# A decoder layer in float32 parts: the expert stage unrolled, its order on TensorE changed, routing weights by DMA, weight split moved

### Which function is being tuned?

```python
N, NE, C, E, S = 6, 8, 2, 256, 2
for j in range(C):                     # two rounds over the same weights
    gate = xt @ Wg[j] + bg[j]          # 8 logits a token
    w = softmax(where(in_top6, gate, -inf))
    h = xt @ Wup[n] + bup[n]           # 6 routed experts, all computed
    h = silu(h @ Wsw[n] + bsw[n]) * h
    eo = h @ Wdn[n] + bdn[n]
    out = sum_n w[:, n] * eo[n]
    sh = xt @ Wsu + bsu                # 2 shared experts, not weighted
    out += (silu(sh @ Wsa + bsa) * sh) @ Wsd + bsd
    xt = res + out                     # res: the stage's own input
x = layernorm(x + xt)
```

### What was edited?

The three engine loops over sequences are gone: eight chunks c = 2i + j are written out. The selector product is gone. Instead ScalarE copies the transposed routing weights to a row tile, a DMA writes six rows to DRAM, and six DMAs read one row each, repeated over 128 partitions, into three buffers that VectorE multiplies by. TensorE's order is new: gate and first up product share their walk over k; the second unit's up product is halved around the first switch product; the wt transpose stands after the third unit's first up half. At a change of sequence the gate and first up product of the next chunk stand ahead of the last down product; at a change of round the last down product goes bank by bank with the bias. x parts are loaded for each k as the last up product lets go of them. The ranks take fewer operations. In the first chunk ScalarE makes the high part of every weight piece and GpSimd the low part (VectorE for the first seven pieces), from four staging buffers. Residual rows and the final norms use four buffers.

```diff
-    STAGES = 2
+    STAGES = TT
...
+        ORDER = [("gate", 0), ("h0", 0), ("h1", 0), ("h0", 1), ("z0", 0), ("z1", 0), ("h1", 1), ("z0", 1), ("z1", 1)]
+        for u in range(2, UNITS):
+            ORDER += [("h0", u), *((("wt", u),) if u == SH else ()), ("h1", u), ("z0", u), ("z1", u)]
+        SLOT = {key: n for n, key in enumerate(ORDER)}
...
+            def write_weights(c):
+                apart(sp, s_wt, 2 * c + 1, s_passed["sp"])
+                sp.dma_start(wb_dram, w_rows[24:24 + N, :]).then_inc(s_wbout, 16)
+                apart(sp, s_wbout, 16 * c + 16, s_passed["sp"])
+            def read_weights(c, e):
+                if e >= WB:
+                    apart(sp, s_hw, ET * (c * N + e - WB + 1), s_passed["sp"])
+                sp.dma_start(wb[:, e % WB, :], wb_dram[e:e + 1, :].to_broadcast([P, S])).then_inc(s_wb[e % WB], 16)
...
+            WEIGHTS_AT = {19: (0, 1, 2), 24: (3,), 29: (4,), 34: (5,)}
             for n, (_, src, k) in enumerate(pieces):
                 if n == STAGES:
-                    sp.dma_start(h[32:64, 1, :], io["b_out"]).then_inc(s_bout, 16)
+                    sp.dma_start(h[:, 1, :], io["b_out"]).then_inc(s_bout, 16)
                 if n >= STAGES:
                     wait_split(sp, n - STAGES + 1)
                 sp.dma_start(piece(n), src).then_inc(s_staged[n % STAGES], 16)
+                if n in WEIGHTS_AT:
+                    if 0 in WEIGHTS_AT[n]:
+                        write_weights(0)
+                    for e in WEIGHTS_AT[n]:
+                        read_weights(0, e)
             wait_split(sp, len(pieces))
-
...
+            for i in range(B):
+                if i:
+                    write_weights(C * i)
+                    for e in range(WB):
+                        read_weights(C * i, e)
+                    store(i - 1)
+                    for e in range(WB, N):
+                        read_weights(C * i, e)
+                    load_res(i)
+                c = C * i + 1
+                write_weights(c)
+                for e in range(N):
+                    read_weights(c, e)
+                if i < B - 1:
+                    for k in range(KT):
+                        if k < KT - 1:
+                            apart(sp, s_xdone, (KT - 1) * i + k + 1, s_passed["sp"])
                         else:
+                            apart(sp, s_slot, filled(c, ("h1", LASTU)), s_passed["sp"])
+                        for part in range(2):
+                            sp.dma_start(xt[part][:, k, :].bitcast(F32),
+                                         x2t_dram[part, i, :, k, :].bitcast(F32)).then_inc(s_xload[k], 16)
...
+            for n in range(FIRST, len(pieces)):
+                dst = pieces[n][0]
+                pool.wait_ge(s_hi, n + 1)
+                pool.tensor_tensor(dst[1], piece(n), dst[0].bitcast(F32), ALU.subtract).then_inc(s_lo, 1)
...
+            def split_hi(n):
+                for n in range(split[0], min(n, len(pieces))):
+                    act.wait_ge(s_staged[n % STAGES], 16 * (n // STAGES + 1))
+                    act.activation(pieces[n][0][0], piece(n), ACT.Copy).then_inc(s_hi, 1)
+                    split[0] = n + 1
+            split_hi(FIRST)
...
+            for c in range(B * C):
+                i, j = divmod(c, C)
+                act.wait_ge(s_slot, filled(c, ("gate", 0)))
+                act.activation(gate_t, bank(c, ("gate", 0))[0:16, :], ACT.Copy).then_inc(s_gatecopy, 1)
+                for u in range(UNITS):
+                    for m in range(ET):
+                        act.wait_ge(s_slot, filled(c, (f"h{m}", u)))
+                        if units(c, u):
+                            act.wait_ge(s_gsplit, ET * units(c, u - 1) + m + 1)
+                        act.activation(h[:, m, :], bank(c, (f"h{m}", u))[:], ACT.Identity,
+                                       bias=b_up[:, u, m:m + 1]).then_inc(s_h, 1)
+                        if u == SH and m == 0:
+                            act.wait_ge(s_slot, filled(c, ("wt", u)))
+                            act.activation(w_rows, bank(c, ("wt", u))[0:32, :], ACT.Copy).then_inc(s_wt, 1)
+                            act.activation(wt[:], bank(c, ("wt", u))[:], ACT.Copy).then_inc(s_wt, 1)
+                    if c == 0:
+                        split_hi(FIRST + 5 * u + 3)
+                    if u == 1:
+                        act.wait_ge(s_dif, c + 1)
+                        act.activation(ex[:], lg[:], ACT.Exp).then_inc(s_exp, 1)
+                    for m in range(ET):
+                        z = bank(c, (f"z{m}", u))
+                        act.wait_ge(s_slot, filled(c, (f"z{m}", u)))
+                        act.activation(z[:], z[:], ACT.Silu, bias=b_sw[:, sw_of(u), m:m + 1]).then_inc(s_silu, 1)
+                    if c == 0:
+                        split_hi(FIRST + 5 * u + 5)
+                if j == 0:
+                    for m in range(KT):
+                        act.wait_ge(s_acc, c * KT + m + 1)
...
+            def gate_and_up(c):
+                i, j = divmod(c, C)
+                free(c, ("gate", 0))
+                free(c, ("h0", 0))
+                for k in range(KT):
+                    if j == 1:
+                        pe.wait_ge(s_xt, i * KT + k + 1)
+                    elif i:
+                        pe.wait_ge(s_xload[k], 16 * 2 * i)
+                    at = (j * KT + k) * 16
+                    for b in range(2):
+                        mm = pe.matmul(bank(c, ("gate", 0))[:], w_gate[:, at:at + P], xt[b][:, k, :],
+                                       start=(k == 0 and b == 0), stop=(k == KT - 1 and b == 1))
+                    if k == KT - 1:
+                        mm.then_inc(s_slot, 1)
+                    if c == 0 and k == 0:
+                        wait_split(pe, need["up", 0])
+                    up_k(c, 0, 0, k)
+                up(c, 0, 1)
+            def last_up(c):
+                for m in range(ET):
+                    free(c, (f"h{m}", LASTU))
+                for k in range(KT):
+                    up_k(c, LASTU, 0, k)
+                    mm = up_k(c, LASTU, 1, k)
+                    if k < KT - 1:
+                        mm.then_inc(s_xdone, 1)
...
-                    def broadcast(u):
-                        free(SLOT["wb", u] - len(ring))
...
+            def last_dn(c):
+                if c % C == 0:
+                    if c == 0:
+                        wait_split(pe, need["dn", LASTU])
+                    for k in range(ET):
+                        pe.wait_ge(s_gsplit, ET * units(c, LASTU) + k + 1)
+                    for m in range(KT):
+                        for k in range(ET):
+                            mm = dn_tile(c, LASTU, k, m)
+                            if m == KT - 1:
+                                mm.then_inc(s_dn, 1)
+                        bias(c, m)
+                else:
+                    dn(c, LASTU, 0)
+                    pe.wait_ge(s_gsplit, ET * units(c, LASTU) + ET)
+                    for m in range(KT):
+                        mm = dn_tile(c, LASTU, ET - 1, m)
+                        if m == KT - 1:
+                            mm.then_inc(s_dn, 1)
+                        bias(c, m)
...
+            begin(0)
+            for c in range(B * C):
+                i, j = divmod(c, C)
+                up(c, 1, 0)
+                sw(c, 0)
+                up(c, 1, 1)
+                dn(c, 0, 0)
+                dn(c, 0, 1)
+                sw(c, 1)
+                for u in range(2, UNITS):
+                    if u == LASTU and j == 1 and i < B - 1:
+                        last_up(c)
+                    else:
+                        up(c, u, 0)
                         if u == SH:
+                            free(c, ("wt", u))
+                            pe.wait_ge(s_gw, c + 1)
                             for t in range(TT):
+                                mm = pe.transpose(bank(c, ("wt", u))[:, t * P:(t + 1) * P], gw[:, t, :],
                                                   ident[:].bitcast(F32))
                             mm.then_inc(s_slot, 1)
+                        up(c, u, 1)
+                    dn(c, u - 1, 0)
+                    if u == LASTU and (j == 0 or i == B - 1):
+                        sw(c, u)
+                        dn(c, u - 1, 1)
+                    else:
+                        dn(c, u - 1, 1)
+                        sw(c, u)
+                if j == 0:
+                    add_x()
+                    last_dn(c)
+                    begin(c + 1)
+                elif i < B - 1:
+                    begin(c + 1)
+                    last_dn(c)
+                else:
+                    last_dn(c)
...
-            def gated(i, j, u):
+            def gated(c, u):
+                n = units(c, u)
                 if u >= SH:
-                    dve.wait_ge(s_slot, filled(i, j, ("wb", u)))
+                    e = u - SH
```

(242 more changed lines are left out.)

370 lines of the change are left out of this document (102 added, 268 removed).

### What does the profiler show before the change?

How to read it: one execution, slowest core, us unless ns; L and a number is a source line. 1 busy time by engine, 2 the same in 40 slices (tenths; PEclk the granted TensorE clock), 3 DMA queues, 4 the chain that set the end, 5 groups by cost and what they waited for, 6 DMA issues and landing times.

```text
span 1534.8 us, 21156 instructions
## 1 busy us (share of the span) xinstructions
PE 1423.7 (93%) x6904; PEld 1140.1 (74%) x6904; DVE 900.1 (59%) x1993; ACT 511.4 (33%) x1142; POOL 225.5 (15%) x242
## 2 busy tenths in 40 slices
PE   7889989888988668999999999999999999999996
PEld 5668767776876557878887887887887887887885
DVE  5766576476577578845555545556454556544555
ACT  2772684285286121222112113122122212112221
POOL 2222123022222069800000000000000000000000
PEclk9999999999999879999999999999999999999998
DMA  7704722750670033200020000011000002000001
GB/s 259 190 19 124 234 69 74 215 137 28 185 213 1 28 96 94 82 0 1 1 85 27 1 1 1 1 69 44 1 0 1 1 1 98 28 0 1 1 0 42
DMA packets 41311, 94.02 MB, mean 61 GB/s; under 512 B 4945, under 2 KB 10833, under 8 KB 38769
## 3 DMA queue, kind: packets, MB, share of 16 engines
q1 hardware_dynamic: 41200, 92.68, 20.1%
HBM read 61.21 MB, written 31.46 MB: 60 GB/s over the span
## 4 chain that ended last, share of the span: by engine, by line
PE 57%; DVE 5%; issue 2%; ACT 1%; DMA 0%; POOL 0%; SPq 0%; DVEq 0%; ACTq 0%; POOLq 0%
PE acc L1326 22%; PE ring L1248 21%; PE ring L1308 11%; PE ring L1347 1%; PE ring L1290 1%; DVE h_hi L1441 1%; PE acc L1375 0%; DVE stats L1513 0%; DVE h_lo L1442 0%; DVE stage L1511 0%; ACT h L1227 0%; DVE g_lo L1463 0%; DVE h L1456 0%; DVE g_hi L1462 0%; PE acc L1336 0%
## 5 line engine op out<-in xcount | busy, mean ns | idle before, releaser
L1235 ACT ACTIVATE ring<-ring,b_sw 128x512 f32<-128x512 f32 x128 | 84.2, 663 | 384.7 <-PE ring L1308 384.6
L1248 PE MATMUL ring<-x_parts_hi,w_up_hi 128*128 128x512 f32 x512 | 201.5, 393 | 0.4 <-issue 0.4
L1248 PE MATMUL ring<-x_parts_hi,w_up_lo 128*128 128x512 f32 x512 | 199.9, 390 | 0.0
L1248 PE MATMUL ring<-x_parts_lo,w_up_hi 128*128 128x512 f32 x512 | 199.7, 390 | 0.0
L1227 ACT ACTIVATE h<-ring,b_up 128x512 f32<-128x512 f32 x128 | 88.2, 690 | 257.2 <-PE ring L1248 229.4
L476 ACT ACTIVATE a_probs<-a_probs,a_ntop 128x512 f32<-128x512 f32 (+3 forms) x256 | 141.1, 555 | 32.2 <-DVE a_ntop L813 22.8
L1450 DVE TENSOR_TENSOR h<-h,ring 128x512 f32<-128x512 f32 x96 | 61.7, 684 | 148.9 <-PE ring L1290 148.9
L809 DVE CUSTOM_DVE_ANT_0 a_probs<-a_s,a_dist 128x512 f32<-128x512 f32 (+3 forms) x256 | 110.3, 487 | 59.3 <-PE a_s L663 51.7
L1441 DVE CAST h_hi<-h 128x512 fp32r<-128x512 f32 x128 | 61.0, 477 | 132.1 <-ACT h L1227 126.4
L1203 POOL TENSOR_SCALAR rstd<-mv 128x1 f32<-128x1 f32 x16 | 4.2, 264 | 867.8 <-DVE mv L1515 867.8
L1456 DVE TENSOR_TENSOR h<-h,ring 128x512 f32<-128x512 f32 x128 | 87.5, 683 | 73.5 <-ACT ring L1235 73.5
(11 more groups left out here) (236 smaller groups left out, 2821.8 us busy)
## 6 DMA issues: line engine op xcount, KB each, us to landing
qk_parts<-a_nat SPq DMA_DIRECT2D x32, 512.0 KB, 3.2
a_stack_q<-qk_parts SPq DMA_DIRECT2D x48, 256.0 KB, 5.0
a_stack_k<-qk_parts SPq DMA_DIRECT2D x48, 256.0 KB, 6.4
a_probs_t<-in_xt SPq DMA_DIRECT2D x4, 1024.0 KB, 4.8
a_x<-in_x SPq DMA_DIRECT2D x4, 1024.0 KB, 8.4
x_rows<-a_x SPq DMA_DIRECT2D x16, 256.0 KB, 6.1
stage<-x_rows SPq DMA_DIRECT2D x14, 256.0 KB, 2.8
out_rows<-stage SPq DMA_DIRECT2D x14, 256.0 KB, 2.0
```

What stands on the lines that cost most here:

```text
L1235: act.activation(z[:], z[:], ACT.Silu, bias=b_sw[:, sw_of(u), m:m + 1]).then_inc(s_silu, 1)
L1248: mm = pe.matmul(out, lhs, rhs, start=(n == 0), stop=(n == len(pairs) - 1))
```

### What were the times without the change?

| what | value |
|---|---|
| time, median of three | 1536.47 us |
| time of the profiled execution | 1536.59 us |
| span in the profile | 1534.8 us |
| TensorE matmuls busy | 1423.7 us (93%) |
| VectorE busy | 900.1 us (59%) |
| ScalarE busy | 511.4 us (33%) |
| GpSimd busy | 225.5 us (15%) |

### What was expected?

TensorE's own stream was taken as the expert stage's bound. Savings of 11 + 11 + 4 + 10 + 3 = 39 us from 1536.5 gave 1497, settled at 1496 us, range 1485 to 1506.

### What happened to the run time?

The edit saved 3.2% of the run time.

The kernel takes 1488.19 us (median of four, 1487.19 to 1489.34) where the kernel before, on the same chips, takes 1537.13 us. The ratio is 0.9681, with a 95% interval of 0.9667 to 0.9696: 49 us less, where 40 were forecast. The time lies within the stated range.

What follows compares the result with a forecast made beforehand.

Steps and rivals of the forecast that it cites:

- the first chunk: First stretch, 24 us lost: halving GpSimd's split, fewer rank operations and a better order give back about 10 us.
- 48 selector matmuls gone: Expert stage: six selector products removed in each of eight chunks, at 0.231 us each, save 11 us.
- four changes of round: Each change of round waits 0.72 us and runs slower around it; four give 1 us each, 4 in all.
- tail: Last matmul to end of last norm, 10.8 us, shortens by about 3 as the accumulators finish one by one.
- matmuls set the pace: Expert stage: TensorE's own stream is the bound, 0.231 us per matmul, so matmuls removed and gaps closed count.
- the new way of the weights: DMA route replacing selector products: most of a unit of time ahead of its first reader, so off the path.
- the gap at a change of sequence: 5 us lost, 2.64 waiting for VectorE, busy with old rows; next gate and up product ahead removes that wait.
- its 10 us for the two changes with a wait: Changes of sequence: two with the wait give 10 us, the third, taken to be milder, 1.
- The way to a slower kernel: ScalarE's weight split plus silus, and DRAM round trip holding VectorE: 6 us per chunk, about 1544 us; slower 0.03.

### Why was the prediction right, and which step of it failed?

**The cause.** The kernel is faster by 49 us because TensorE, whose pace sets the expert stage, has fewer matmuls and almost no gaps. The largest part, about 17 us, came at the changes of sequence, and more than half of it, 9.3 us, from the two jumps back of VectorE's loop that are gone. About 14 us more came in the first chunk (one sequence in one round), where the expert weights are split, and 11 from the selector matmuls that are gone. The parts, measured between the starts of each chunk's first gate matmul:

| part | forecast us | measured us | from |
|---|---|---|---|
| 48 selector matmuls gone | 11 | 11 | a unit takes 13.86 us, was 14.10 |
| jump of VectorE's loop, two changes of sequence | } | 9.3 | that loop alone written out in the kernel before |
| order, and what else changed, at three changes of sequence | } 11 | about 8 | what is left of the periods |
| four changes of round | 4 | 4.0 | old order put back: 1.10 + 1.05 + 1.10 + 0.74 |
| first chunk: weight split moved | } | 8.5 | split put back on GpSimd: 131.27, was 122.77 |
| first chunk: staging buffers | } 10 | up to 5.4 | two buffers for four, GpSimd splitting: 136.67, was 131.27 |
| tail | 3 | 3.0 | from the start of the last matmul to the end of the span 9.8, was 12.8 |
| attention ended later | 0 | -1.2 | first gate 543.25, was 542.08 |

The measured parts add up to 48.0 of the 49.3 us between the two profiled spans. The 8 us are a remainder: with VectorE's loop written out the three sequences take 238.3 us on average and after the change 231.75; from these 6.6 us go 2.8 for twelve selectors and 1.1 for the round, and 2.7 are left, three times. With the last down product alone put back ahead of the next gate in the new kernel, the three sequences became 2.4, 2.4 and 2.8 us longer, 7.5 in all; 1.33 us of each is a wait that the kernel before did not have, so the two figures agree in size but not in their make-up.

**Right: matmuls set the pace.** The prediction counted selectors at the stage's pace of 0.231 us each, and the unit period fell by just one such slot. It also put the new way of the weights, through DRAM and back, off TensorE's path: VectorE waits 9.7 us in all for those loads, in eight waits of at most 1.7 us, and no wait of TensorE is for them.

**Failed: what stood behind the gap at a change of sequence.** The prediction said that TensorE waits 2.64 us for VectorE because VectorE is busy with the old rows, and that the new order removes the wait. But right before the work that TensorE waited for, VectorE sat idle for 2.92 us at the jump back of its loop. With only that loop written out, and the old order kept, the wait vanished and the two sequences became 5.1 and 4.2 us shorter. The old rows' sums, moments and norms stood ahead in the chain as before, some 4.5 us of it, and by themselves they caused no such wait. The jump cost TensorE more than its own length, for behind the wait its matmuls started 0.43 us apart, at the lower clock. In the kernel before:

```profile
825.50 0.50 PE L1308 MATMUL ring<-h_hi,w_sw_hi 128*128 128x512 f32 x1 [2.64 <-DVE h_lo L1442]
...
827.07 0.63 PE L1308 MATMUL ring<-h_lo,w_sw_hi 128*128 128x512 f32 x1
827.50 0.63 PE L1308 MATMUL ring<-h_hi,w_sw_lo 128*128 128x512 f32 x1
827.92 0.63 PE L1308 MATMUL ring<-h_hi,w_sw_hi 128*128 128x512 f32 x1
```

The jump was worth 9.3 us in the old order, and the order, with what else changed there, about 8 more without the jump. No run kept VectorE's loop in the new order, so whether that order would have hidden the jump, as the prediction's step had it for this wait, is open. The prediction had 11 us for all, so this term was too small by 6. That its 10 us for the two changes with a wait lie near the 9.3 of the jumps is luck in part: the lost time was read off rightly, its cause was not, and the gain of the order itself was left out. The clue was in the trace of before: the wait's releaser was VectorE, and VectorE's own idle time ahead of it had no releaser. The third change of sequence, which has no jump, had no wait above 0.58 us.

**Too small: the first chunk.** Forecast were 10 us from less work on GpSimd, fewer rank operations and a better order. The moved split gave 8.5: VectorE's splits take 1662 ns beside GpSimd's and 692 without. The four staging buffers, which the prediction did not price, gave up to 5.4: with two, and GpSimd splitting, ScalarE waits 3.66 us for its seventh piece ahead of the gate copy. That is the price of two buffers in the new kernel; the kernel before waited 3.40 us at the same place, but for VectorE's set-up work, so this share is not proven. Outside these two, order and rank operations can have given little: 2.7 us are left in the chunk, and the selectors (1.4) and the change of round (0.7) take most of them. The whole chunk, without those two, gave about 14.5 us where 10 were forecast.

**Right: the changes of round and the tail.** The prediction took 1 us for each change of round, from a wait of 0.72 us before it, and 3 us for the tail; both were met. The tail's 10.8 us were counted from the first of the last four matmuls; from the last one the last norm ended 10.2 us later, and after the change 7.2 us. At a change of round, with the last down product back in its old order, TensorE waited 0.81 us and lost 1.1 us, 0.74 at the first.

**The way to a slower kernel did not open.** It was feared that ScalarE would hold up its silus for weight splits, and VectorE wait in each chunk for weights. TensorE's only waits behind the stage's first loads are 0.4 us long in all.

### What carries over to other kernels?

When the bounding engine waits for another one, follow the other one back too: whether it was busy or idle, and if idle without a releaser, whether a loop's end stands there. Only the jump that lies between two steps of the chain has to go: here VectorE's loop alone was written out, the other engines kept theirs, and the wait was gone. Where a split or copy on GpSimd runs beside VectorE work from SBUF, count VectorE's time at the rows of that stretch and not at its usual length.

### What did the runs show of the hardware?

- The jump back of VectorE's loop left it idle for 2.92 and 2.78 us at the two changes. The Trainium skill, "Advanced Engine Details and Errata", section "Control Flow Timing", gives about 108 ns for a compare-and-branch; the trace has more than twenty times that, and the measurement decides. The Trainium skill, "Runtime: NRT & Kernel Launch", section "Instruction fetch mechanics", says that prefetch is purely sequential, in blocks of 256 instructions, and that a taken branch to a target outside the two blocks held has to wait until the target's block is fetched. The idle 2.9 us at the end of a long loop would fit that, but no run here varied the loop's length, so the mechanism stays open.
- TensorE crossed the end of its own loop in the kernel before without idle time: the last bias matmul and the next sequence's gate follow each other at the usual pace (1.08 us for four bias matmuls from 797.49 us, gate at 798.41). Only at the twelfth matmul behind it, at 801.47 us, stand 0.37 us without a releaser, and at the next two changes of sequence less than 0.25.
- Waits of 0.55 and 1.33 us left the granted clock at 1.00 around them; behind a wait of 2.64 us nine matmuls started 0.43 to 0.51 us apart, with a granted clock of 0.53 from 826.5 to 829.7 us, so mostly at 1.2 GHz.
- Beside GpSimd's part of the split, VectorE's product with the routing weights, whose two operands are now both in SBUF, took 1670 ns on average in ten of its twelve uses in the first chunk; its form before, with one operand in PSUM, took 682 beside GpSimd. In the kernel after this price of the DMA route cost TensorE little: its only wait in that stretch is 0.37 us.
